# A Mamba-2 layer on one core: four gate tiles in a unit's second step, five in its fourth, and two moved operations

### What is the reference?

```python
proj = hidden_states @ in_proj_w.T
gate, xBC, dt = jnp.split(proj, [INTER, INTER + CONV_DIM], axis=-1)
xBC = silu(causal_conv_4_taps(xBC) + conv_b)
x, Bm, Cm = jnp.split(xBC, [INTER, INTER + NG * SS], axis=-1)
scores = jnp.einsum('bclhn,bcshn->bchls', Cc, Bc) * Lmat       # Lmat = exp of differences of cs, lower triangle
Ydiag = jnp.einsum('bchls,bcshp->bclhp', scores, xdt)
states = jnp.einsum('bclhn,bchl,bclhp->bchpn', Bc, decay_states, xdt)
new = carry * cd + st                                          # over the chunks
Yoff = jnp.einsum('bclhn,bchpn,bchl->bclhp', Cc, prev, jnp.exp(cs))
Y = Ydiag + Yoff + x * D
yg = Y * silu(gate)
rstd = rsqrt(mean(yg ** 2, over a group) + EPS)
out = (yg * rstd) * norm_w
return out @ out_proj_w.T
```

### What was edited?

The lists of jobs of a unit's steps are dealt out anew. Before, the steps held c g c g c, then c g g g, then c g c g c, then c g c c; after, they hold c c g c g, then g g g g, then c g c c, then c c c c g. In the second step VectorE's second half of the exponents and two of the eight rests of the output weights come before the addition to the state, the other six after it. On TensorE the sum of squares of the step before comes after the projection's first pass of eight matmuls instead of before it.

```diff
--- before.py
+++ after.py
@@ -246,17 +246,15 @@
 
             u, q = divmod(n, CPB)
             if u + 1 < U:
-                c = [[0, 1, 2], [3], [4, 5, 6], [7, 8, 9]][q]
-                g = [[0, 1], [2, 3, 4], [5, 6], [7]][q]
+                kinds = [[("c", 0), ("c", 1), ("g", 0), ("c", 2), ("g", 1)],
+                         [("g", 2), ("g", 3), ("g", 4), ("g", 5)],
+                         [("c", 3), ("g", 6), ("c", 4), ("c", 5)],
+                         [("c", 6), ("c", 7), ("c", 8), ("c", 9), ("g", 7)]][q]
                 if n == 0:
                     return [[("c", 1, 0)], [], [("c", 1, 1)], [], [("c", 1, 2)]]
-                if q == 1:
-                    kinds = [("c", c[0]), ("g", g[0]), ("g", g[1]), ("g", g[2])]
-                elif q == CPB - 1:
-                    kinds = [("c", c[0]), ("g", g[0]), ("c", c[1]), ("c", c[2])]
-                else:
-                    kinds = [("c", c[0]), ("g", g[0]), ("c", c[1]), ("g", g[1]), ("c", c[2])]
                 parts = [[(k, u + 1, t)] for k, t in kinds]
+                if n == CPB * (G - 1) - 1:
+                    return parts[:3] + [parts[3] + parts[4], []]
                 return parts + [[]] * (5 - len(parts))
             f = [[("f", i, x) for x in range(2)] for i in range(FT)]
             return {0: [[], [], [], [("x", c) for c in range(CPB)], f[0]],
@@ -1015,12 +1013,15 @@
                         group_sums(u + 1)
                     exponents(n + 1, 0)
                 evacuate(j[2])
+                if q == 1:
+                    exponents(n + 1, 1)
+                    scale_wo(u, 0, 2)
                 if q < CPB - 1:
                     state(n)
-                if n + 1 < NS:
+                if q == 1:
+                    scale_wo(u, 2, XT)
+                elif n + 1 < NS:
                     exponents(n + 1, 1)
-                if q == 1:
-                    scale_wo(u, 0, XT)
                 if n:
                     mean_square(n - 1)
                 scores(n)
@@ -1144,6 +1145,10 @@
                     else:
                         down(job)
 
+            def square_sum(n):
+                pe.wait_ge(red_done, n + 1)
+                pe.matmul(pB[:, 0:1], red[:, :], ones[:, :], start=True, stop=True).then_inc(ssq_mm, 1)
+
             def project_out(n):
                 u, q = divmod(n, CPB)
                 job = ("p", n)
@@ -1152,6 +1157,7 @@
                 ring_free(job)
                 for t in range(XT):
                     pe.matmul(bank(job)[:, :], yhl[:, 0, t, :], wo[:, 0, t, :], start=(t == 0), stop=False)
+                square_sum(n)
                 pe.wait_ge(y_lo, n + 1)
                 for t in range(XT):
                     pe.matmul(bank(job)[:, :], yhl[:, 1, t, :], wo[:, 0, t, :], start=False, stop=False)
@@ -1160,10 +1166,6 @@
                     mm = pe.matmul(bank(job)[:, :], yhl[:, 0, t, :], wo[:, 1, t, :], start=False,
                                    stop=(t == XT - 1))
                 mm.then_inc(out_mm, 1)
-
-            def square_sum(n):
-                pe.wait_ge(red_done, n + 1)
-                pe.matmul(pB[:, 0:1], red[:, :], ones[:, :], start=True, stop=True).then_inc(ssq_mm, 1)
 
             def x_by_token(n):
                 u, q = divmod(n, CPB)
@@ -1251,7 +1253,6 @@
                 if late(n):
                     run(j[3])
                 if n:
-                    square_sum(n - 1)
                     project_out(n - 1)
                 if not late(n):
                     run(j[3])
@@ -1273,7 +1274,6 @@
                 mm.then_inc(yd_mm, 1)
 
             run(tail)
-            square_sum(NS - 1)
             project_out(NS - 1)
             run([("d", 0)] + [("x", c) for c in range(CPB, NCH - 1)])
             run([("d", 1), ("x", NCH - 1), ("d", 2), ("d", 3)])
```

### Where does the old version spend its time?

The page is one execution under the profiler, slowest core; times in us unless marked ns, Lnnn a source line. Parts: engine busy times, 40 slices in busy tenths (PEclk is TensorE's granted clock), DMA queues, the critical chain, the costliest instruction groups (busy, mean ns, idle before and its releaser), DMA issues. The chain is left out here.

```text
span 1794.6 us, 26841 instructions
## 1 busy us (share of the span) xinstructions
PE 1743.1 (97%) x10160; PEld 1387.2 (77%) x10160; DVE 1345.2 (75%) x1626; ACT 1122.4 (63%) x1468; POOL 889.1 (50%) x643
## 2 busy tenths in 40 slices
PE   8889999999999999999999999999999999899998
PEld 7668788887878787778888887878788878686583
DVE  5688887888888988788887888888888888664112
ACT  4766757576766667676758676676667676551120
POOL 3344555554554655355555455555655455543140
PEclk9999999999999999999999999999999999999999
DMA  5653535354534435344635353434534343633130
GB/s 167 199 147 94 171 106 175 106 163 115 153 101 144 137 116 164 117 141 129 209 106 172 102 163 96 160 113 121 166 115 147 115 149 104 177 86 104 30 91 24
DMA packets 167344, 233.00 MB, mean 130 GB/s; under 512 B 26320, under 2 KB 98640, under 8 KB 167216
## 3 DMA queue, kind: packets, MB, share of 16 engines
q1 hardware_dynamic: 167216, 231.28, 42.7%
HBM read 224.94 MB, written 6.29 MB: 129 GB/s over the span
## 5 line engine op out<-in xcount | busy, mean ns | idle before, releaser
L1111 PE MATMUL ring<-hid,w 128*128 128x512 f32 (+1 forms) x3984 | 964.5, 396 | 10.0 <-DVE hid L1037 2.9
L1111 PEld LDWEIGHTS ring<-hid,w 128*128 128x128 f32 (+1 forms) x3984 | 738.5, 188 | 182.7 <-issue 27.3
L521 POOL TENSOR_TENSOR w<-w_room,w 128x512 fp32r<-128x512 f32 (+1 forms) x332 | 425.1, 1288 | 464.7 <-ACT w L628 463.5
L796 DVE SCALAR_TENSOR_TENSOR cacc<-ring,cpar,cacc 128x511 f32<-128x511 f32 (+2 forms) x480 | 358.7, 748 | 220.7 <-ACT cacc L638 208.2
L638 ACT ACTIVATE cacc<-ring,cpar 128x512 f32<-128x512 f32 x160 | 123.9, 774 | 214.1 <-PE ring L1111 210.2
L628 ACT ACTIVATE w<-w_room 128x512 fp32r<-128x512 f32 (+1 forms) x332 | 203.8, 620 | 16.5 <-DMA w_room<-w_pieces 9.6
L706 ACT ACTIVATE E<-E 128x1024 f32<-128x1024 f32 x128 | 135.2, 1057 | 101.3 <-DVE E L879 100.7
L646 ACT ACTIVATE xc<-cacc 128x512 f32<-128x512 f32 x160 | 100.9, 631 | 117.3 <-DVE cacc L796 117.2
L879 DVE TENSOR_TENSOR E<-E,pM 128x1024 f32<-128x1024 f32 x128 | 155.3, 1213 | 5.4 <-DMA E<-cs_rows 3.9
L557 POOL TENSOR_TENSOR yhl<-y,yhl 128x1024 fp32r<-128x1024 f32 x64 | 153.6, 2400 | 0.0
L887 DVE TENSOR_TENSOR E<-E,pM 128x1024 f32<-128x1024 f32 x128 | 149.9, 1212 | 0.0
(11 more groups left out here) (103 smaller groups left out, 2058.6 us busy)
## 6 DMA issues: line engine op xcount, KB each, us to landing
w_room<-w_pieces SPq DMA_DIRECT2D x288, 256.0 KB, 3.0
E<-cs_rows SPq DMA_DIRECT2D x128, 512.0 KB, 4.8
wo_room<-w_out SPq DMA_DIRECT2D x64, 512.0 KB, 5.4
ecsb<-ecs_rows SPq DMA_DIRECT2D x96, 256.0 KB, 4.5
w_room<-ffn_gate SPq DMA_DIRECT2D x20, 256.0 KB, 3.2
w_room<-ffn_up SPq DMA_DIRECT2D x20, 256.0 KB, 3.2
acc<-hid_rows SPq DMA_DIRECT2D x8, 256.0 KB, 4.2
stat_rows<-wo_room SPq DMA_DIRECT2D x1, 2048.0 KB, 8.2
```

The costliest lines, as they stand in the source:

```text
L521: pool.tensor_tensor(w[:, k, 1, :, 0:r], w_room[:, k, 1, :, 0:r], w[:, k, 0, :, 0:r].bitcast(F32), ALU.subtract).then_inc(w_lo, 1)
L796: dve.scalar_tensor_tensor(out=o, in0=bank(job)[:, 0:S - d], scalar=cpar[:, u % 2, t, TAPS - 1 - d:TAPS - d], in1=o, op0=ALU.mult, op1=ALU ...
L1111: mm = pe.matmul(bank(job)[0:r, :], w[:, wslot(job), x, k, 0:r], hid[:, v, k, :], start=(i == 0), stop=(i == len(passes) - 1))
```

### How long did it take before?

| | |
|---|---|
| time, median of 3 runs | 1798.39 us (1795.75 to 1799.84) |
| the profiled execution's own time, its span | 1796.4 us, 1794.6 us |
| TensorE matmul busy | 1743.1 us (97%) |
| VectorE busy | 1345.2 us (75%) |
| ScalarE busy | 1122.4 us (63%) |
| GpSimd busy | 889.1 us (50%) |
| mean granted TensorE clock | 0.993 |

### Did it help?

Change in run time: -0.32%.

| | before | after |
|---|---|---|
| time, median (9 runs each) | 1797.27 us | 1791.83 us |
| range | 1795.13 to 1799.84 us | 1789.41 to 1793.04 us |
| ratio, 95% interval | | 0.9968 (0.9957 to 0.9978) |
| the profiled execution's own time, its span | 1796.4 us, 1794.6 us | 1789.87 us, 1788.1 us |
| TensorE idle before the diagonal product, in sum | 17.1 us | 6.3 us |

The kernel is 5.4 us faster, 0.32%, where about 15 us were forecast. First the page's busy times after: engine, busy us, share of the span, instructions.

What follows compares the result with a forecast made beforehand. TensorE, busy 97% of the span, was taken to bound the kernel, so only its waits could be won. The 17.1 us less some 1.5 us of leftovers gave about 15 us, from 1798.4 to 1783.5 us, between 1779 and 1793 us.

Steps and rivals of the forecast that it cites:

- TensorE bounds the kernel, and only its waits can be won.: Whole kernel: TensorE is busy for 97% of the span, so only its waits can be won.
- forecast sum of about 15 us: Whole kernel: 17.1 us of waits less some 1.5 us for leftovers in first and last units, about 15 us won.
- the 17.1 us of waits: TensorE before the diagonal product, ending with VectorE's scores: 17.1 us in 16 waits, one in each unit.
- The wait should go altogether.: Second step, before the diagonal product: the 0.98 us wait vanishes, as VectorE has 2.32 us less ahead of the scores.
- The later sum of squares hides the reduction's lateness in the fourth step.: Fourth step: the sum of squares, one pass (about 2 us) later, hides the reduction's lateness from the extra taps.
- the added convolution against the added tile of TensorE: Fourth step: one more TensorE tile (about 2.8 us) and one more VectorE convolution (2.3 us) about cancel.
- the way to a slower end: Fourth step: VectorE limits, TensorE waits about 1.5 us in 14 units, 21 us against 15 won: 1804 us; slower, chance 0.06.
- The convolution taken out gives VectorE 2.32 us, and the move of the state's addition fills a wait.: Second step, VectorE: 2.32 us less ahead of the scores; exponents and two rests fill a wait for the state's product.
- Moving the sum of squares makes room for the added convolution.: Fourth step: the sum of squares one pass later, about 2 us, hides the reduction's lateness from the added convolution's taps.

### Why was the prediction right in direction and wrong in size?

The main cause of the gain lies in the second step of a unit. There a convolution's taps (2.3 us) no longer stand ahead of VectorE's scores, and VectorE makes exponents and two rests (the low parts of the split output weights) in the time in which it would otherwise wait for the state's product. So its scores come earlier, and TensorE's wait for them ahead of the diagonal product, the last work of a step, fell from 0.98 to 0.26 us. The second step fell from 24.32 to 23.60 us, 10.8 us over 15 units. About half is paid back in the fourth step (0.35 us in each unit, net of the tile that moved there from the third), and 5.4 us are measured between the medians.

- *TensorE bounds the kernel, and only its waits can be won.* Right. With the wait gone from the second steps and the fourth step's loss removed too, the kernel took 1782.67 us beside 1798.59 us, 15.9 us less. The wait's share of this is some 14 us (0.99 us in each unit); the rest lies in stretches that the forecast did not have, so that it meets the forecast sum of about 15 us so closely is in part luck. One reading was off: the 17.1 us of waits were not one in each unit, but 14.8 us in 15 second steps and 2.3 us in the first step of all, which the change does not touch.
- *The wait should go altogether.* This step failed. The forecast left the eight rests at their old 5.38 us, 0.67 us each. At their new place the first two ran beside two splits of input weights on GpSimd and took 3.23 us together. With the splits moved behind GpSimd's next operation and nothing else altered, they took 1.41 us together, the wait was gone, the second step was 23.27 us, and the kernel took 1787.24 us instead of 1791.83. So the collision cost 0.33 us a step, about 5 us of the missing gain. A rest reads two tensors in SBUF, and so does a split. The Trainium skill, in "SBUF — State Buffer", section "Who interferes with whom", says that a VectorE instruction with two inputs in SBUF contends with a GpSimd instruction that reads SBUF; the section "Summary: rules for kernel authors" of the same page says that the second to issue is blocked until the first is through. The traces agree: in fourteen second steps each of the two rests ended 0.55 us after the split beside it. The convolution's taps, which take one input from PSUM, are a control: in the changed kernel 171 of them ran beside a split and 309 did not, and both have a mean of 748 ns.
- *The later sum of squares hides the reduction's lateness in the fourth step.* This step failed too. The forecast set the added convolution against the added tile of TensorE, but that tile comes behind the sum of squares, where it gives the reduction (the sums on VectorE that the sum of squares needs) no time. From the start of the diagonal product to the reduction's end 12.07 us pass before (633.82 to 645.89 us) and 14.30 us after (628.90 to 643.20 us), 2.2 us more. The sum of squares moved by one pass, the projection's first eight matmuls, 1.8 us. The 0.4 us between them were more than the 0.3 us of slack that the old place had (reduction's end at 645.89 us, sum of squares at 646.19 us). The lateness of 0.1 us that is left cost more than itself, as the second pass starts 0.28 us later than where nothing waits (2.24 us after the first, not 1.96). The prediction named such a wait, but only as the way to a slower end. With the sum of squares a second pass later, in this step alone, the step fell from 24.53 to 24.22 us and the kernel took 1789.52 us. That is some 0.3 us in about 14 units, the other 4 to 5 us of the missing gain.
- *The convolution taken out gives VectorE 2.32 us, and the move of the state's addition fills a wait.* Right together, but neither counts alone. With the state's addition back ahead of the exponents and the rests and the rest of the change kept, VectorE stood idle 2.45 us for the state's product, TensorE waited 0.98 us as before the change, and the kernel took 1803.49 us. With the state's move alone in the kernel before, it took 1797.99 us, no difference that can be measured (ratio 0.9980 to 1.0001).
- *Moving the sum of squares makes room for the added convolution.* Right in kind, though not to the last tenth, and worth much more than was said: with the sum back ahead of the projection TensorE waited 40.2 us for the reduction, in first and fourth steps alike, and the kernel took 1844.82 us.

Two terms lie outside these steps, and the prediction had neither. In the last unit, where the job lists are the same, the profiled kernel after gained 2.9 us: 2.1 us of it are two waits for the reduction, 0.20 and 1.91 us, that the later sum of squares removed, and with the sum back ahead of the projection they were there again (0.29 and 2.01 us). Around the change of sequences it lost 1.4 us against the other units. There TensorE's wait for VectorE's split of the second sequence's inputs grew from 2.9 to 3.7 us (2.9 us in both kernels with the old job lists, 3.7 to 4.1 us in all six with the new ones), and a wait of 0.70 us for the reduction stood in the fourth step, which went with the sum of squares a second pass later. What the later sum of squares is worth alone in the kernel before was not run.

### What carries over to other kernels?

When an operation is moved to fill a gap, look at what the other engines do in that gap: an instruction with two SBUF inputs, 0.74 us in a quiet stretch, took up to 1.79 us beside GpSimd. Work taken off an engine helps only as far as that engine isn't waiting for something else right behind it; ask what releases the next instruction in its list. When a tile moves to another step, check each small result that the bounding engine picks up there, to the tenth of a microsecond: here a result that was late by 0.1 us cost 0.3 us in every round.

### What did the runs show of the hardware that was not expected?

The rests of the output weights on VectorE and the splits of input weights on GpSimd took turns. The first rest started at 690.49 us, 0.29 us behind the first split, and took 0.78 us longer than the 0.74 us alone; the second split took 1.74 us instead of about 1.29, and the second rest 1.78 us. The first split ended at 691.46 us and the first rest at 692.01 us, the second split at 693.17 us and the second rest at 693.72 us, 0.55 us each time. On VectorE this shows as longer instructions and as busy time (114.5 us for the rests instead of 86.2), not as a wait, so no table of waits names it.

A wait of TensorE can cost more than its length. In the kernel with the sum of squares ahead of the projection, thirteen of the fourth steps had the same wait of 1.9 us, but six of them were 28.0 us long instead of 26.4. Stretches of 1 us of such a step (columns: stretch, its length, busy time of PE, PEld, DVE, ACT and POOL, the granted clock, DMA share and GB/s), the wait from 264.6 to 266.5 us:

```profile
265.00:266.00 1.00, 0.00 (x0) 0.00 (x0) 1.00 (x2) 1.00 (x3) 0.00 (x0) 1.00 0.08 27
...
268.00:269.00 1.00, 1.00 (x3) 0.78 (x3) 0.96 (x2) 0.92 (x1) 0.00 (x0) 0.50 0.00 0
269.00:270.00 1.00, 1.00 (x4) 0.76 (x3) 0.96 (x3) 0.00 (x0) 0.00 (x0) 0.50 0.00 0
...
271.00:272.00 1.00, 1.00 (x6) 0.82 (x5) 1.00 (x3) 0.79 (x1) 0.55 (x1) 1.00 0.00 0
```

Behind the wait the granted clock was 0.50 (1.2 of 2.4 GHz) for about 3 us, and the projection's first pass took 3.39 us instead of 2.10. In the step from 352.03 us, with a wait of the same length, it stayed at 1.00. The six steps cost 1.6 us each, 10 us together, most of the 15 us that this kernel lost beyond what its two waits were expected to cost. Why the clock fell behind six of these waits and not behind the other seven stays open.
